# Attention scores in two row tiles of 64 rows, the shift rows handed on by a small transfer

## The edit

The four heads of a group become two pairs. Each pair has 48 operand rows and 4 shift rows in its own half of the 128 rows (0 to 63, 64 to 127), so a score matmul reads 48 rows, and a transposed one 52, of one half. `km` loses half of its size, since only one other head's rows are zero. A score unit writes one bank for each pair; its mask is added by two matmuls for each pair, over 64 rows each. The transposed scores come in couples, one head of either pair, into the two banks of `ps_b`; there are 12 of them in a group where there were 11. VectorE splits the shifts in GpSimd's place; ScalarE writes the transposed rows to `shift_rows_sb`, and SyncE's queue takes them to both halves of `qd` in two transfers. A group's operands take 12 transfers where they took 10, from a doubled `qk_split`. The value products of key tiles 3 and 2 move to the end of their own group, those of 1 and 0 stay in the next one. The projections of q and k move from the second group of a batch to the first, and the transposes of the output by one place each.

```diff
 BIG = 1.0e30
-ROWS = 3 * HG * D
-ROWS_SHIFTED = ROWS + 2 * HG
-MAX_UNITS = [(0, (0, 1)), (0, (2, 3)), (1, (0, 1)), (1, (2, 3)), (2, (0, 1, 2, 3)), (3, (0, 1, 2, 3))]
+HALF = P // 2
+PH = HG // 2
+QROWS = PH * D
+ROWS = 3 * QROWS
+ROWS_SHIFTED = ROWS + 2 * PH
+MAX_UNITS = [(0, (0, 2)), (0, (1, 3)), (1, (0, 2)), (1, (1, 3)), (2, (0, 1, 2, 3)), (3, (0, 1, 2, 3))]
 NU = len(MAX_UNITS)
-EXP_UNITS = [(3, (0,)), (3, (1,)), (3, (2,)), (3, (3,)), (2, (0,)), (2, (1,)), (2, (2,)), (2, (3,)),
-             (1, (0, 1)), (1, (2, 3)), (0, (0, 1, 2, 3))]
+EXP_UNITS = [(3, (0,)), (3, (2,)), (3, (1,)), (3, (3,)), (2, (0,)), (2, (2,)), (2, (1,)), (2, (3,)),
+             (1, (0, 1)), (1, (2, 3)), (0, (0, 1)), (0, (2, 3))]
 NV = len(EXP_UNITS)
 SHIFT_PLACE = 8
-def exp_bank(v):
-    return v % 2 if v < SHIFT_PLACE else (v + 1) % 2
-USES = ["xT", "otr0", "otr1", "otr2", "q", "otr3", "k", "onT", "oproj", "v", "xfT", "logits"]
+def exp_bank(g, v):
+    return (g + (v if v < SHIFT_PLACE else v + 1)) % 2
+def shift_bank(g):
+    return (g - 1) % 2
+def side(r, rows):
+    return slice(HALF * r, HALF * r + rows)
+USES = ["xT", "q", "k", "otr0", "otr1", "otr2", "otr3", "onT", "oproj", "v", "xfT", "logits"]
 TAIL = ("otr0", "otr1", "otr2", "otr3", "onT", "oproj", "xfT", "logits")
...
         pt = sb("pt", [P, NT, HG, T])
-        km = sb("km", [P, G, HG, T], F32R)
+        km = sb("km", [P, G, PH, T], F32R)
         qd = sb("qd", [P, G, T], F32R)
...
         spare = sb("spare", [P, 2, T])
-        qk_split = sb("qk_split", [P, 2, 2, T], F32R)
+        qk_split = [sb(f"qk_split{i}", [P, 2, 2, T], F32R) for i in range(2)]
         vraw = sb("vraw", [P, NT, C])
...
         shift = sb("shift", [P, NT, 2 * HG])
+        shift_rows_sb = sb("shift_rows_sb", [2 * HG, T], F32R)
         o_raw = sb("o_raw", [P, G, T])
...
                     sp.wait_ge(st_ready, s * (G * NV) + (NV * (g + 1) - G * NV))
-                rows_of = HG * D
-                sp.dma_start(qd[0:2 * rows_of, g, :].bitcast(F32),
-                             qk_split[rows_of * g:rows_of * (g + 1), 0, :, :].bitcast(F32)).then_inc(kq_in[g], 16)
-                sp.dma_start(qd[2 * rows_of:ROWS, g, :].bitcast(F32),
-                             qk_split[rows_of * g:rows_of * (g + 1), 0, 0, :].bitcast(F32)).then_inc(kq_in[g], 16)
+                for r in range(2):
+                    own = slice(QROWS * (2 * g + r), QROWS * (2 * g + r + 1))
+                    sp.dma_start(qd[side(r, 2 * QROWS), g, :].bitcast(F32),
+                                 source[own, 0, :, :].bitcast(F32)).then_inc(kq_in[g], 16)
+                    sp.dma_start(qd[HALF * r + 2 * QROWS:HALF * r + ROWS, g, :].bitcast(F32),
+                                 source[own, 0, 0, :].bitcast(F32)).then_inc(kq_in[g], 16)
                 if isinstance(s, int) and s == 0:
...
                     sp.wait_ge(operands_cleared, g + 1)
-                for j in range(HG):
-                    own = slice(rows_of * g + D * j, rows_of * g + D * (j + 1))
-                    sp.dma_start(km[2 * D * j:2 * D * (j + 1), g, j, :].bitcast(F32),
-                                 qk_split[own, 1, 0, :].bitcast(F32).unsqueeze(1).broadcast_to([D, 2, T])
-                                 ).then_inc(kq_in[g], 16)
-                    sp.dma_start(km[2 * rows_of + D * j:2 * rows_of + D * (j + 1), g, j, :].bitcast(F32),
-                                 qk_split[own, 1, 1, :].bitcast(F32)).then_inc(kq_in[g], 16)
-
-            for g in range(G):
-                place_group(0, g)
+                for r in range(2):
+                    for i in range(PH):
+                        own = slice(QROWS * (2 * g + r) + D * i, QROWS * (2 * g + r) + D * (i + 1))
+                        top, low = HALF * r + 2 * D * i, HALF * r + 2 * QROWS + D * i
+                        sp.dma_start(km[top:top + 2 * D, g, i, :].bitcast(F32),
+                                     source[own, 1, 0, :].bitcast(F32).unsqueeze(1).broadcast_to([D, 2, T])
+                                     ).then_inc(kq_in[g], 16)
+                        sp.dma_start(km[low:low + D, g, i, :].bitcast(F32),
+                                     source[own, 1, 1, :].bitcast(F32)).then_inc(kq_in[g], 16)
+
+            def hand_shift(b, g):
+
+                sp.wait_ge(shift_placed, b * G + (g + 1))
+                for r in range(2):
+                    sp.dma_start(qd[HALF * r + ROWS:HALF * r + ROWS_SHIFTED, g, :].bitcast(F32),
+                                 shift_rows_sb[2 * PH * r:2 * PH * (r + 1), :].bitcast(F32)).then_inc(shift_in, 16)
...
-            for g in range(G):
-                place_group(1, g)
-            with sp.Fori(1, B - 1) as b:
+            place_group(0, 0, 0)
+            place_group(0, 1, 0)
+            hand_shift(0, 0)
+            place_group(0, 2, 0)
+
+            def iteration(b, tail, stage, parity):
                 for g in range(G):
-                    place_group(b + 1, g)
-                save_xf(b - 1, use_number(b, "xfT"))
+                    if follower(b, g, stage):
+                        hand_shift(*follower(b, g, stage))
+                    if g == 0 and not tail:
+                        place_group(0, G - 1, 0)
+                    if stage:
+                        place_group(b + 1, g, 1 - parity)
+                if tail and stage:
+                    save_xf(b - 1, use_number(b, "xfT"))
+
+            iteration(0, tail=False, stage=True, parity=0)
+            with sp.Fori(0, (B - 2) // 2) as i:
+                iteration(i * 2 + 1, tail=True, stage=True, parity=1)
+                iteration(i * 2 + 2, tail=True, stage=True, parity=0)
+            iteration(LAST, tail=True, stage=False, parity=1)
             sp.wait_ge(xf_saved, 32 * (B - 2) + 1)
...
                 width = T - P * t
-                pitch = 512 if width > 256 else width
-                a = ps_a[u % 2]
-                per_bank = T // pitch
-                heads_of = [heads[i:i + per_bank] for i in range(0, len(heads), per_bank)]
-                banks = [a[:, T * i:T * i + len(js) * pitch].rearrange("p (j k) -> p j k", k=pitch)
-                         for i, js in enumerate(heads_of)]
-                for bank, js in zip(banks, heads_of):
-                    nc.tensor.matmul(bank[:, :, 0:width], qd[0:ROWS, g, P * t:P * t + P],
-                                     km[0:ROWS, g, js[0]:js[-1] + 1, P * t:T], start=True, stop=False)
-                for bank, js in zip(banks, heads_of):
-                    last = nc.tensor.matmul(bank[:, :, 0:P], ident_bf[:, :],
-                                            mask_bf[:, :].unsqueeze(1).broadcast_to([P, len(js), P]),
-                                            start=False, stop=True)
+                banks = [ps_a[u % 2][:, T * r:T * (r + 1)] for r in range(2)]
+                if len(heads) == 2:
+                    pair = slice(heads[0], heads[0] + 1)
+                else:
+                    pair = slice(0, PH)
+                outs = [bank[:, 0:(pair.stop - pair.start) * width].rearrange("p (i k) -> p i k", k=width)
+                        for bank in banks]
+                for r in range(2):
+                    nc.tensor.matmul(outs[r], qd[side(r, ROWS), g, P * t:P * t + P],
+                                     km[side(r, ROWS), g, pair, P * t:T], start=True, stop=False)
+                for s, cols in enumerate((HALF, P)):
+                    for r in range(2):
+                        mask = mask_bf[side(r, HALF), s, 0:cols].unsqueeze(1).broadcast_to(
+                            [HALF, pair.stop - pair.start, cols])
+                        last = nc.tensor.matmul(outs[r][:, :, 0:cols], pick_bf[side(r, HALF), s, :], mask,
+                                                start=False, stop=s == 1)
                 last.then_inc(scores_ready, 1)
...
                 if v == 0:
-                    pe.wait_ge(shift_placed, n + 1)
+                    pe.wait_ge(shift_in, n * 32 + 32)
                 if v == SHIFT_PLACE + 1 and not (isinstance(n, int) and n == B * G - 1):
...
                 width = P * (k + 1)
-                bank = ps_b[exp_bank(v)]
+                bank = ps_b[exp_bank(g, v)]
                 for i, j in enumerate(heads):
+                    rows = side(j // PH, ROWS_SHIFTED)
                     last = nc.tensor.matmul(bank[:, i * width:i * width + width],
-                                            km[0:ROWS_SHIFTED, g, j, P * k:P * k + P],
-                                            qd[0:ROWS_SHIFTED, g, 0:width], start=True, stop=True)
+                                            km[rows, g, j % PH, P * k:P * k + P],
+                                            qd[rows, g, 0:width], start=True, stop=True)
                 last.then_inc(st_ready, 1)
...
                             scores(*ahead[m])
                     scores_ahead(0)
-                    if has_before:
-                        values(*before, 3)
                     scores_T(b, g, 0)
```

(169 more changed lines are left out.)

95 lines of the change are left out of this document (42 added, 53 removed).

## What the kernel has to compute

```python
q = (x @ Wq.T + bq).reshape(B, T, H, D)
k = (x @ Wk.T + bk).reshape(B, T, H, D)
v = (x @ Wv.T + bv).reshape(B, T, H, D)
scores = jnp.einsum('bqhd,bkhd->bhqk', q, k) * attn_scale[0]
scores = jnp.where(mask[None, None], -jnp.inf, scores)
attn = jax.nn.softmax(scores, axis=-1)
out = jnp.einsum('bhqk,bkhd->bqhd', attn, v).reshape(B, T, C)
...
x = x + _layernorm(_L0_attn_ref(_layernorm(x, axis=-1), ...), axis=-1)
x = x + _layernorm(_L0_ffn_ref(_layernorm(x, axis=-1), ...), axis=-1)
```

## Where the time went without the edit

| what | value |
| --- | --- |
| median of 3 runs | 653.78 us |
| profiled execution, own time | 655.15 us |
| span, granted TensorE clock | 653.3 us, 0.952 |
| TensorE matmul busy | 596.8 us (91%) |
| VectorE busy | 474.3 us (73%) |
| ScalarE busy | 361.6 us (55%) |
| GpSimd busy | 305.6 us (47%) |
| first splits of the shifts from 100 to 400 us (GpSimd) | 24 |

### Profiler output for the unedited kernel

The page is one execution under the profiler, slowest core; times in us unless marked ns, Lnnn a source line. Parts: engine busy times, 40 slices in busy tenths (PEclk is TensorE's granted clock), DMA queues, the critical chain, the costliest instruction groups (busy, mean ns, idle before and its releaser), DMA issues.

```text
span 653.3 us, 12439 instructions
## 1 busy us (share of the span) xinstructions
PE 596.8 (91%) x3688; PEld 389.6 (60%) x3688; DVE 474.3 (73%) x949; ACT 361.6 (55%) x641; POOL 305.6 (47%) x449
## 2 busy tenths in 40 slices
PE   2589999999999999999999999878998879999993
PEld 2355556556556656656656656445876557787772
DVE  3685666886876867877876778894687986767764
ACT  2056666666556656666666666544456345555451
POOL 5713534534633632642642543442474435656553
PEclk9678999999989989999999999969999999999997
DMA  8320210220220210221221223000102011011001
GB/s 270 86 42 15 51 34 16 53 64 15 51 63 5 57 34 32 50 43 36 48 44 36 48 44 102 2 29 4 34 1 81 0 49 49 2 48 48 16 0 33
DMA packets 20717, 28.35 MB, mean 43 GB/s; under 512 B 4272, under 2 KB 9040, under 8 KB 20560
## 3 DMA queue, kind: packets, MB, share of 16 engines
q1 hardware_dynamic: 20688, 28.00, 17.6%
HBM read 9.11 MB, written 6.29 MB: 24 GB/s over the span
## 4 chain that ended last, share of the span: by engine, by line
PE 69%; DVE 13%; POOL 5%; issue 5%; ACT 4%; DMA 1%; SPq 1%; POOLq 0%; ACTq 0%; DVEq 0%
PE ps_b L470 13%; PE ps_o L486 12%; PE ps_a L437 10%; PE ps_a L440 4%; PE ps_a L397 4%; DVE negmax L934 4%; PE ps_a L399 4%; PE ps_a L398 4%; PE ps_m L496 2%; POOL km L1371 2%; DVE after L901 2%; PE ps_o L397 2%; PE ps_o L398 2%; PE ps_o L399 2%; POOL rstd L1251 2%
## 5 line engine op out<-in xcount | busy, mean ns | idle before, releaser
L747 ACT ACTIVATE pt<-ps_b 128x512 f32<-128x512 f32 (+1 forms) x352 | 191.5, 558 | 129.7 <-PE ps_b L470 125.7
L934 DVE TENSOR_REDUCE negmax<-ps_a 128x2 f32<-128x1024 f32 (+2 forms) x192 | 196.9, 1040 | 49.1 <-PE ps_a L440 47.1
L470 PE MATMUL ps_b<-qd,km 104*128 104x256 f32 (+3 forms) x512 | 169.5, 391 | 5.4 <-ACT pt L747 4.3
L1371 POOL TENSOR_TENSOR km<-pt,km 128x512 fp32r<-128x512 f32 x72 | 92.9, 1291 | 91.8 <-ACT km L838 90.8
L470 PEld LDWEIGHTS ps_b<-qd,km 104*128 104x128 f32 x512 | 86.2, 197 | 75.8 <-ACT pt L747 36.9
L437 PE MATMUL ps_a<-km,qd 96*128 96x512 f32 (+1 forms) x352 | 116.2, 405 | 10.6 <-DMA km<-qk_split 7.4
L1274 POOL TENSOR_SCALAR_AFFINE_SELECT pt<-pt 64x512 f32<-64x512 f32 x128 | 88.4, 690 | 76.5 <-ACT pt L747 56.7
L486 PE MATMUL ps_o<-pt,vaug 128*32 128x512 f32 (+3 forms) x1024 | 100.9, 470 | 0.9 <-POOL pt L1279 0.9
L831 ACT ACTIVATE pt<-ps_a,b13c 128x512 f32<-128x512 f32 x72 | 49.4, 688 | 63.1 <-PE ps_a L399 62.2
L1168 DVE SCALAR_TENSOR_TENSOR pt<-ps_a,b13c,pt 128x512 f32<-128x512 f32 x64 | 47.8, 747 | 35.8 <-PE ps_b L615 31.1
L437 PEld LDWEIGHTS ps_a<-km,qd 96*128 96x128 f32 x352 | 64.1, 201 | 15.8 <-issue 7.5
(11 more groups left out here) (151 smaller groups left out, 863.4 us busy)
## 6 DMA issues: line engine op xcount, KB each, us to landing
qd<-qk_split SPq DMA_DIRECT2D x32, 128.0 KB
km<-qk_split SPq DMA_DIRECT2D x128, 32.0 KB
qd<-qk_split SPq DMA_DIRECT2D x32, 64.0 KB
km<-qk_split SPq DMA_DIRECT2D x128, 16.0 KB
xfT_kept<-xfs_hi SPq DMA_DIRECT2D x8, 256.0 KB, 2.1
xfT_kept<-xfs_lo SPq DMA_DIRECT2D x8, 256.0 KB, 2.2
xfT_hi<-xfT_kept SPq DMA_DIRECT2D x8, 256.0 KB, 3.1
xfT_lo<-xfT_kept SPq DMA_DIRECT2D x8, 256.0 KB, 3.3
```

The lines of the kernel that those rows point to most:

```text
L470: last = nc.tensor.matmul(bank[:, i * width:i * width + width], km[0:ROWS_SHIFTED, g, j, P * k:P * k + P], qd[0:ROWS_SHIFTED, g, 0:width], ...
L747: nc.scalar.activation(pt[:, k, heads[0]:heads[0] + len(heads), T - width:T], src, ACT.Exp).then_inc(exps_done, 1)
L934: nc.vector.tensor_reduce(negmax[:, g % 2, t, heads[0]:heads[0] + len(heads)], src, AX.X, ALU.max, negate=True).then_inc(maxes_done, 1)
L1371: nc.gpsimd.tensor_tensor(h_lo[p % 3], hbuf[p % 3], h_hi[p % 3].bitcast(F32), ALU.subtract).then_inc(h_split, 1)
```

## Timing with the edit

Change in run time: +1.7%.

The changed kernel takes 665.03 us (median of 4 runs, 661.06 to 671.34), against 653.25 us for the kernel before beside it. The ratio is 1.0166, with a 95% interval of 1.0109 to 1.0223: it is slower. A run more than 1.5% above the fastest of its kernel, here the one of 671.34 us, is left out of every ratio. The profiled execution took 661.06 us, the least of the four, with a span of 659.3 us and a mean granted clock of 0.923; before, the profiled execution took 655.15 us with a span of 653.3 us at 0.952.

What follows compares the result with a forecast made beforehand. TensorE was taken to bound the kernel; 2.2 us less work per group, not all of it showing, brings 12.5 us to 11.2. 1.3 us times 32 groups is 42 us, so 654 - 42 = 612 us, range 585 to 652 us.

Steps and rivals of the forecast that it cites:

- TensorE sets the pace: Where the change acts, TensorE is the limit: busy 49.28 of 50 us, against VectorE 38.95 and ScalarE 31.94.
- the two row tiles overlap: Score and transposed score matmuls: two row tiles of 64 rows run side by side, as narrow column tiles already seemed to.
- this frees 2.2 us per group: Score and transposed score matmuls: overlap takes about 1.1 us off each half, 2.2 us of TensorE's 12.5 per group.
- The masks, which the forecast took as even: Mask matmuls on TensorE: they grow in number but pair up, so no change in time was counted.
- the 4.4 forecast for a batch: Scores and transposed scores, each: a fall of about 1.1 us per group of four heads.
- The forecast's price of 0.225 us a piece: Score matmuls of 512 columns: each further one costs about 0.225 us; ten pieces make 2.25 us per group.
- What was allowed for waits, 0.9 us per group: TensorE's saving of 2.2 us per group would not all show, as transposed pairs wait for two exponentials of 558 ns each.
- the sum had 1.3: Net saving per group, from 12.5 to 11.2 us; times 32 groups, 42 us for the whole kernel.
- the order costs little beyond that: New order of work: no separate price; the sum only let part of the 2.2 us per group not show.
- the shift transfer would be waited for: Shift rows sent by transfer, landing ahead of a group's first transposed score: if waited for, some 0.5 us more per group.
- The strongest way to the other side: Row tiles do not overlap and the shift transfer is waited for: 670 us; chance of slower by over 0.2%, 0.22.

## Looking back

### Why the prediction was wrong

The forecast was 612 us, with 585 to 652 us as range; the kernel takes 665.03 us, 1.8% above the 653.25 us beside it. The main cause: against the same order with the old matmuls, the row tiles win only 2.3 us a batch, and the first batch, with more waits and more time at TensorE's lower clock, loses 12.2 us, as much as six later batches win. So the cost of the new order itself, 8.7 us by the medians, is left as a loss.

The numbers, from the profiled executions of the kernel before, of the changed kernel, and of a third one with the changed kernel's order but the old matmuls of 96 and 104 rows, without shift transfers. ScalarE copies the shift rows of each group once; the sixth copy comes late in the fifth group, just behind the first batch.

| us | before | new order, old matmuls | changed |
| --- | --- | --- | --- |
| until ScalarE's sixth copy of shift rows | 97.3 | 96.3 | 108.5 |
| a later batch at the upper clock | 49.3 | 50.7 | 48.4 |
| TensorE busy in it | 48.6 | 48.9 | 44.0 |
| TensorE idle in it | 0.7 | 1.8 | 4.4 |
| granted clock, 20 to 60 us | 0.66 | 0.71 | 0.50 |
| granted clock, 60 to 100 us | 0.96 | 1.00 | 0.76 |
| span | 653.3 | 658.2 | 659.3 |

(Busy and idle are the shares of 250 to 300 us, times the batch: 49.28, 48.20 and 45.41 us busy of 50. The profiled executions differ by less than the medians: the order alone costs 4.9 us by the spans, the whole change 6.0.)

**That TensorE sets the pace** was right: it was idle 0.7 us of a batch before.

**That the two row tiles overlap** was right. Two score matmuls of 512 columns take 0.50 us in place of 0.63, and with both pairs of heads put into one row tile a batch at the upper clock took 54.6 us in place of 48.4. The Trainium skill, page "TensorEngine Tiling (Array Packing)", section "Theoretical Speedup", allows up to twice the speed for a contraction of at most 64 rows. The trace agrees that they overlap; 0.50 us in place of 0.63 is less than twice.

**That this frees 2.2 us per group (8.8 us a batch)** is the term that was mis-sized. TensorE's busy time fell by 4.9 us a batch, 1.2 us per group, against the same order with the old matmuls. With both pairs in one row tile it was 48.22 of 50 us, 52.7 us a batch, so the overlap did take off 8.7 us; but before any overlap the tiles added 52.7 - 48.9 = 3.8 us. Where it went is worked out from the records of the same batches (each matmul counted from its start to the next start, at most to its own end; us a batch, an estimate, as the ends are modelled):

| us | before | new order, old matmuls | both pairs in one row tile | changed |
| --- | --- | --- | --- | --- |
| scores | 9.9 | 10.9 | 11.4 | 6.9 |
| transposed scores | 15.6 | 15.2 | 14.9 | 12.1 |
| masks | 3.0 | 3.0 | 5.0 | 2.9 |
| value products | 10.8 | 10.3 | 10.3 | 10.3 |
| transposes and projections, 128 rows | 9.1 | 9.4 | 11.3 | 11.4 |

Three things stand out. The masks, which the forecast took as even because they pair up, came out even, though they grew from 352 to 768. The scores won 4.1 us of the 4.4 forecast for a batch, the transposed ones 3.1 of 4.4. And the transposes and projections, which the change leaves as they were, took 2.0 us more, which was in no term; why they do was not tried. (The forecast's price of 0.225 us a piece rests on 0.405 us for one matmul, a mean over 512 and 384 columns; those of 512 columns alone took 0.395 us, which makes 0.235.)

What was allowed for waits, 0.9 us per group, was about right: TensorE's idle time rose from 0.7 to 4.4 us a batch, 0.93 us per group. Net, the tiles give 50.7 - 48.4 = 2.3 us a batch, 0.58 us per group, and the change as a whole 49.3 - 48.4 = 0.9 us a batch, 0.23 us per group where the sum had 1.3.

**That the order costs little beyond that** was wrong, as it was not priced apart. With the new order and the old matmuls the kernel took 660.28 us against 651.54 beside it, and a later batch 50.7 us in place of 49.3, of which 1.1 us are idle time of TensorE. Its waits from 110 to 400 us show where (engine, line and what it waited for: us in total, times, longest). The kernel before, where the transposed scores wait for the exponentials:

```profile
PE ps_b L470 <- ACT pt L747: 2.8, 6, 0.5
```

The kernel with the new order and old matmuls, where the transposes of the shifts do (L473):

```profile
PE ps_b L473 <- ACT pt L768: 9.4, 23, 0.5
```

and the changed kernel, where the transposed scores are L519 and the transposes of the shifts L501:

```profile
PE ps_b L519 <- ACT pt L799: 9.0, 25, 0.4
PE ps_b L501 <- DVE shift L1007: 7.7, 10, 0.8
PE ps_b L501 <- ACT pt L799: 6.4, 14, 0.6
PE ps_m L545 <- DVE qk_split L976: 2.8, 6, 0.5
```

In the new order the transposes of the shifts stand right behind a couple of transposed scores, which fills both banks, and so they wait for exponentials. Once the matmuls get shorter, the transposed scores wait for exponentials as well, and the transposes for VectorE's split too.

**That the shift transfer would be waited for** was a worry without ground for the later batches: with it left out they still took about 48.4 us. It counts in the first batch alone. There, without it and with the operands placed in one go, the sixth copy came at 104.3 us in place of 108.5, and the stretch from the first copy to the sixth got 6.1 us shorter; with late operands in the kernel before, the sixth copy came at 100.8 in place of 97.3.

**What was not thought of is the first batch, its waits and its clock.** The sum took column prices from a stretch at the upper level and used them for 32 groups. The first batch of the changed kernel ran through 20 to 60 us at 0.50. From 20 us to the sixth copy, the windows of the changed kernel and of the new order with the old matmuls are these (length, busy us and instructions of TensorE, its weight loads, VectorE, ScalarE, GpSimd; clock, DMA share, GB/s):

```profile
20.00:108.50 88.50, 71.00 (x476) 36.45 (x476) 49.95 (x80) 39.67 (x77) 21.41 (x37) 0.66 0.21 35
```

```profile
20.00:96.30 76.30, 66.94 (x391) 38.71 (x392) 52.38 (x82) 39.79 (x78) 27.50 (x40) 0.85 0.21 38
```

So 8.1 of the 12.2 us are more idle time of TensorE and 4.1 us more busy time, although the row tiles need less of it where the clock is up. Its waits for transfers in this stretch are 7.5 us longer: 12.2 us for operands against 7.1, and 2.4 us for shift rows against none. Taking them away did not give all of that back. Neither the first batch's operands sent earlier, from ScalarE's queue (664.28 us), nor ScalarE's weight work moved out of the way (668.38 us) nor the shift transfers left out (660.21 us) gave back the 12 us; the sixth copy came at 106.0, 114.4 and 104.3 us, where the new order with the old matmuls has it at 96.3. And taking rows away from the kernel before, 48 in place of 96 and 52 in place of 104, with all waits and all matmuls kept, made it 1.434 times as slow: in its profile the clock stood at 0.50 from 100 to 150 us, from 300 to 350 us and from 400 to 450 us while TensorE was busy 50.00 of 50 us. The Trainium skill, page "TensorE: Matmul & The Clock Gate", section "Part 1: The HAM clock gate", says that a monitor sets the clock by how busy the engine has been. By busy time the trace disagrees here: busy 50.00 of 50 us, TensorE stayed at the lower level (0.50).

**The strongest way to the other side** was put as row tiles that do not overlap, with a wait for the shift transfer, 670 us. That the time came near it is luck, for it came by another way: the tiles overlap, and in later batches the wait does not show.

The balance of the changed kernel against the new order with the old matmuls is about even: 108.5 - 96.3 = 12.2 us lost by the sixth copy, 12.5 us won in the six batches after it (303.3 us, from 96.3 to 399.6, against 290.8, from 108.5 to 399.3), and 1.4 us lost in what follows; the spans are 659.3 and 658.2 us. By the medians, each against the kernel before beside it, the loss is 11.8 and 8.7 us, and the intervals of the two ratios overlap. So the row tiles, with the transfers that they need, paid nothing that shows, and what the order costs stands as the loss.

What stays open: in the first batch, TensorE both uses few rows and waits more (busy 26.78 of 40 us from 20 to 60 us, against 32.53 with the same order and 96 rows), and how much of the lower clock is due to each was not separated. In the middle batches the overlapping tiles hold the upper clock. That the lower clock can go with fewer rows and no waits is shown by the kernel before with rows taken away.

### What to carry to other kernels

Before matmuls are split into row tiles, look at the waits and the granted clock in the first stretch and in the last, and do not price those from the middle; matmuls of half the rows that aren't overlapped can cost far more than their columns (804.11 us here, with both pairs in one row tile). Try the order that a new layout asks for with the old matmuls first: here it alone cost 8.7 us, and the gain of the tiles had to start from there. After a split, look also at the matmuls that it left alone: here those of 128 rows took 11.4 us a batch in place of 9.4, by the estimate above, while the doubled masks cost nothing more once they paired up.

### What the runs showed of the hardware that was not expected

At about equal busy time, TensorE's granted clock differed with the rows that the score matmuls read: with 96 and 104 rows it was 1.00 at 49.28 of 50 us busy, from 250 to 300 us; with 48 and 52 rows and the same instructions it was 0.50 at 50.00 of 50 us busy, from 300 to 350 us, though 1.00 at 15.00 of 15 us busy from 155 to 170 us. In the kernel with both pairs in one row tile it stayed at 0.50 from 110 to 210 us, at 49.48 of 50 us busy, and was at 1.00 from 380 to 430 us, at 48.22, with the same kind of matmuls. So either level can go on for long with the same work; what brought it up in between is not known.

The clock column can be wrong at the start of a trace. In the execution with the first batch's operands sent earlier it says 1.00 for 20 to 60 us, while two matmuls of 512 columns at 53 us started 0.43 us apart, where the changed kernel at the upper level has 0.23 us.
